# Depthwise-tap building reordered on three engines, clears moved between engines, and 28 warming matmuls, in a window-attention kernel

## The diff under test

Five edits in one kernel. VectorE's second clear (128x3138 words) is dropped and GpSimd clears those words: it now clears four chunks of 784 before it merges the convolution weights, once the batch-norm scale is ready, and the rest behind the merge. The warming transposes go from 20 to 28. On TensorE the first group of taps in a row is built behind the attention of two rows back, not ahead of it. On ScalarE, in rows that build taps, the first half of the next x row is normalised in its place of the other images, ahead of the attention's result and no longer between the two banks of v. ScalarE also reads the attention's result and only then the first group of taps.

```diff
--- before.py
+++ after.py
@@ -59,7 +59,7 @@
     NP = len(PASSES)
     QUARTERS = ((0, 0), (1, 1), (0, 1), (1, 0))
     TAP_GROUPS = -(-T // WB)
-    WARM_UP = 20
+    WARM_UP = 28
 
     ctx = ExitStack()
     with ctx:
@@ -239,7 +239,7 @@
         taps_f32 = taps[:].bitcast(F32)
         TAP_WORDS = (2 * CP * T2 + P - T2) // 2
 
-        DVE_CLEARS, ACT_CLEARS = 3 * (TAP_WORDS // 8), 2 * (TAP_WORDS // 8)
+        DVE_CLEARS, ACT_CLEARS = TAP_WORDS // 8, 2 * (TAP_WORDS // 8)
         CLEAR = TAP_WORDS // 16
 
         def qk_parts(u, g):
@@ -412,11 +412,16 @@
                 one = w7[:, :, WS // 2, WS // 2]
                 nc.gpsimd.tensor_tensor(one, one, ones[:].broadcast_to([P, KC]), ALU.add).then_inc(weff_ready, 1)
 
+            def clear_taps(lo, hi):
+                for at in range(lo, hi, CLEAR):
+                    m = nc.gpsimd.memset(taps_f32[:, at:min(at + CLEAR, hi)], 0.0)
+                m.then_inc(taps_zero, 1)
+
+            half_way = DVE_CLEARS + ACT_CLEARS + 4 * CLEAR
+            pool.wait_ge(bn_ready, 1)
+            clear_taps(DVE_CLEARS + ACT_CLEARS, half_way)
             merge_taps()
-            pool.wait_ge(bn_ready, 1)
-            for lo in range(DVE_CLEARS + ACT_CLEARS, TAP_WORDS, CLEAR):
-                m = nc.gpsimd.memset(taps_f32[:, lo:min(lo + CLEAR, TAP_WORDS)], 0.0)
-            m.then_inc(taps_zero, 1)
+            clear_taps(half_way, TAP_WORDS)
 
             def split_xn(i, r):
                 if r >= 2:
@@ -677,10 +682,10 @@
                     before = 0 if r < N1 else CONV_BEFORE if ahead else CONV_BEFORE_LAST
                     if r < N1 or ahead:
                         project_qk(i, r, (0, 1))
+                    if r >= 2:
+                        attend(i, r - 2)
                     for g in taps_here[0:1]:
                         build_taps(r, g)
-                    if r >= 2:
-                        attend(i, r - 2)
                     if r < N1 or ahead:
                         project_qk(i, r, (2, 3))
                     else:
@@ -827,12 +832,12 @@
                         qk_high(i, r, (0, 1))
                     if i == 0 and r == 1:
                         act.wait_ge(taps_zero, 4)
-                    for g in taps_here[0:1]:
-                        read_taps(g)
-                    if not taps_here and r < N1 and (ahead or r + 2 < N1):
+                    if r < N1 and (ahead or r + 2 < N1):
                         normalise(i, r + 2, (0,))
                     if r >= 2:
                         read_o(i, r - 2)
+                    for g in taps_here[0:1]:
+                        read_taps(g)
                     if r < N1 or ahead:
                         qk_high(i, r, (2, 3))
                     for g in taps_here[1:]:
@@ -844,8 +849,6 @@
                                       UP_OUT).then_inc(weights_hi, 1)
                     if r < N1:
                         v_high(i, r, (0,))
-                        if taps_here and (ahead or r + 2 < N1):
-                            normalise(i, r + 2, (0,))
                         v_high(i, r, (1,))
                         if ahead or r + 2 < N1:
                             normalise(i, r + 2, (1,))
@@ -883,7 +886,7 @@
             vare, root, scale, bias, tmp = (bna[:, n] for n in range(5))
             dve.wait_ge(bn_loaded, 16)
             nc.vector.tensor_tensor(vare, var, consts[:, 0], ALU.add).then_inc(var_ready, 1)
-            nc.vector.memset(taps_f32[:, 0:DVE_CLEARS // 3], 0.0).then_inc(taps_zero, 1)
+            nc.vector.memset(taps_f32[:, 0:DVE_CLEARS], 0.0).then_inc(taps_zero, 1)
             dve.wait_ge(root_ready, 1)
             then(nc.vector.reciprocal(tmp, root))
             then(nc.vector.tensor_tensor(tmp, tmp, vare, ALU.mult))
@@ -893,7 +896,6 @@
             then(nc.vector.tensor_tensor(scale, gamma, tmp, ALU.mult))
             then(nc.vector.tensor_tensor(tmp, mean, scale, ALU.mult))
             nc.vector.tensor_tensor(bias, beta, tmp, ALU.subtract).then_inc(bn_ready, 1)
-            nc.vector.memset(taps_f32[:, DVE_CLEARS // 3:DVE_CLEARS], 0.0).then_inc(taps_zero, 1)
 
             def low(dst, whole, scale, high):
```

## The program it belongs to

```
x: (32, 256, 56, 56) f32; windows of 7x7; 4 heads of 64
x_n = batch_norm(x)                                  # by mean, var, gamma, beta
xw  = windows of x_n                                 # 64 per image
q, k = einsum(w_qk, xw); v = einsum(w_v, xw)         # 1x1 convolutions
attn = softmax(q k^T / 8); x_spa = attn v            # 49x49 per window and head
xc = x_spa * attn_w + conv3(v) * c3_w + conv5(v) * c5_w + conv7(v) * c7_w + v
out = x + einsum(w_proj, xc)                         # depthwise convs stay inside a window
```

## Baseline

| quantity | value |
|---|---|
| time, median of 3 | 546.61 us (545.73 to 548.11) |
| profiled execution, its own time | 546.39 us |
| its span on the slowest core | 544.6 us (cores 538.5 to 544.6) |
| TensorE matmul busy | 506.9 us (93%) |
| VectorE busy | 392.7 us (72%) |
| ScalarE busy | 323.6 us (59%) |
| GpSimd busy | 206.1 us (38%) |
| chain that ended last | PE 72%, DVE 18%, ACT 5%, issue 3% |
| q and k projections (line 509) | 768 matmuls of 392 columns, 144.4 us busy |
| granted TensorE clock, 0 to 20 / 20 to 28 / 28 to 40 / 40 to 105 us | 0.91 / 0.90 / 0.92 / 1.00 |

### Profiler output for the unedited kernel

How to read it: one execution, slowest core, us unless ns; L and a number is a source line. 1 busy time by engine, 2 the same in 40 slices (tenths; PEclk the granted TensorE clock), 3 DMA queues, 4 the chain that set the end, 5 groups by cost and what they waited for, 6 DMA issues and landing times.

```text
span 544.6 us, 24286 instructions; the slowest of 8 cores (538.5 to 544.6 us)
## 1 busy us (share of the span) xinstructions
PE 506.9 (93%) x11098; PEld 397.6 (73%) x11098; DVE 392.7 (72%) x738; ACT 323.6 (59%) x582; POOL 206.1 (38%) x208
## 2 busy tenths in 40 slices
PE   4899999999989999997999999999999999997994
PEld 3567777779757787787866777878975877787872
DVE  7679888855896767672697775775588777664695
ACT  7678888844526776763433777665343666753430
POOL 6624443330643533540444344433245333521130
PEclk9899999998999999998999999999999999999998
DMA  7622221140032323323022223325003211330007
GB/s 183 160 67 66 72 81 33 33 134 21 1 118 58 95 58 117 104 64 117 2 86 64 68 82 78 111 91 151 4 2 119 61 33 34 104 109 4 2 1 237
DMA packets 37046, 41.24 MB, mean 76 GB/s; under 512 B 3664, under 2 KB 32464, under 8 KB 36944
## 3 DMA queue, kind: packets, MB, share of 16 engines
q1 hardware_dynamic: 36944, 39.68, 25.6%
HBM read 13.99 MB, written 12.85 MB: 49 GB/s over the span
## 4 chain that ended last, share of the span: by engine, by line
PE 72%; DVE 18%; ACT 5%; issue 3%; DMA 0%; DVEq 0%
PE ps L509 23%; PE ps L527 13%; PE ps L584 9%; PE ps L610 9%; DVE xb L993 6%; PE ps L552 5%; PE ps L571 4%; PE ps L651 4%; DVE O L978 3%; PE ps L629 2%; DVE Pn L945 2%; ACT taps L798 2%; DVE mx L943 2%; DVE xc L986 1%; PE ps L489 1%
## 5 line engine op out<-in xcount | busy, mean ns | idle before, releaser
L509 PE MATMUL ps<-xn,wqk 128*128 128x392 f16 x768 | 144.4, 338 | 2.5 <-DVE wqk L900 2.0
L438 POOL TENSOR_TENSOR Pn<-Pn,rs 128x392 f32<-128x392 f32 x64 | 53.8, 860 | 203.2 <-DVE rs L954 203.2
L509 PEld LDWEIGHTS ps<-xn,wqk 128*128 128x128 f16 x768 | 70.0, 97 | 56.7 <-issue 6.8
L527 PE MATMUL ps<-wv,xn 128*64 128x128 f16 x3072 | 92.4, 220 | 0.0
L527 PEld LDWEIGHTS ps<-wv,xn 128*64 128x64 f16 x3072 | 86.8, 110 | 5.3 <-issue 4.7
L446 POOL TENSOR_TENSOR xc<-O,xc 128x392 f16<-128x392 f32 x47 | 43.3, 934 | 118.0 <-ACT xc L793 118.0
L651 PE MATMUL ps<-xc,wp 128*128 128x392 f16 x384 | 68.9, 329 | 6.2 <-DVE xb L993 5.8
L900 DVE SCALAR_TENSOR_TENSOR vc<-ps,vc 128x512 f16<-128x512 f32 x64 | 44.1, 689 | 39.7 <-ACT vc L761 39.7
L741 ACT ACTIVATE xf<-xb,bna 128x392 f32<-128x392 f32 x64 | 69.3, 1092 | 0.0
L767 ACT ACTIVATE Pn<-Pn 128x392 f32<-128x392 f32 x64 | 34.5, 539 | 53.9 <-DVE Pn L945 53.9
L761 ACT ACTIVATE vc<-ps 128x512 f16<-128x512 f32 x64 | 38.1, 596 | 46.8 <-PE ps L527 38.5
(11 more groups left out here) (76 smaller groups left out, 677.7 us busy)
## 6 DMA issues: line engine op xcount, KB each, us to landing
kd<-k SPq DMA_DIRECT2D x64, 196.0 KB, 3.0
out_x<-xb SPq DMA_DIRECT2D x12, 784.0 KB, 5.3
xb<-in_x SPq DMA_DIRECT2D x8, 784.0 KB, 8.0
xb<-in_x SPq DMA_DIRECT2D x6, 448.0 KB, 3.5
xb<-in_x SPq DMA_DIRECT2D x6, 336.0 KB, 3.1
out_x<-xb SPq DMA_DIRECT2D x2, 980.0 KB, 5.7
xb<-in_x SPq DMA_DIRECT2D x2, 588.0 KB, 8.2
out_x<-xb SPq DMA_DIRECT2D x2, 588.0 KB, 5.1
```

The source lines that it names most:

```text
L438: nc.gpsimd.tensor_tensor(Pw[:, b], Pw[:, b], rs[:, b].unsqueeze(2).broadcast_to([P, N2, T]), ALU.mult).then_inc(p_ready, 1)
L509: m = nc.tensor.matmul(tokens(qk_parts(0, g)[1]), wqk[:, u, kc, h * P:(h + 1) * P], xn[:, v, r % 2, kc, :, 0:T], start=(n == 0 and kc == 0 ...
L527: m = nc.tensor.matmul(ps[DH * e:DH * (e + 1), bank, j % WB * CP:(j % WB + 1) * CP], xn[:, u, r % 2, kc, j], wv[:, v, kc, e], start=(n == ...
```

## A guess before measuring

While taps are built, a loop through ScalarE, TensorE and VectorE bounds each row, no engine alone. -1.4 - 0.6 + 1.6 - 0.3 = -0.7 us, with the clock's half -1.5 us: 545.1 us, range 542.9 to 547.3.

## On the chip

Run time went up by 0.53%.

Over 19 runs of each, the changed kernel took 550.70 us in the median (547.91 to 599.24) and the kernel before 547.36 us (545.30 to 560.29). The ratio of after to before is 1.0053, 95% interval 1.0029 to 1.0077: slower by 2.9 us (1.6 to 4.2), where 545.1 us and a gain of 1.5 us were forecast. The profiled execution had a span of 547.2 us on its slowest core (539.9 to 547.2 us over the cores), 544.6 us before.

A forecast was written before the change was run, and what follows sets the result against it.

The forecast's parts named there:

- The step that failed: Behind the building of taps everything keeps its order, so what is won or lost there moves the end one for one.
- Rows 2 to 6: Normalising and reading O delay ScalarE's read of the first taps: loss 0.3 us in each of five rows, 1.6 us.
- The second group: Taps in rows 2 to 6: built at 55.51 us, it must wait for a read ending near 56.1 us, 0.6 us later.
- the normalisation taken out from between the banks of v: Rows 2 to 6: the second bank of v, complete some 0.2 us before its read, is all the removal returns.
- Prologue and row 1: Prologue: start 0.4 us sooner, slow stretch gone 1.4 us; 1.4 of 1.8 us survive GpSimd's split. Row 1: 0.6 us more.
- half of 1.6 us: Row 1, second half of the projections: a fast clock gains 1.6 us if it comes, counted half.
- Row 7: Row 7, with a single small group of taps, gains 0.3 us.
- The strongest rival: Added wait 0.7 us a row instead of 0.3, prologue's gain swallowed by GpSimd's split: 548.5 us; slower given 0.08.

The follow-up runs named there:

- the prologue's part alone: Changed kernel without its row part: GpSimd clears ahead of and behind the merge, 28 warming transposes, rows ordered as before; 0.9987 (0.9959 to 1.0014) of the kernel before.
- the rows' part alone: Changed kernel without its prologue part: clears and 20 warming transposes as before, rows ordered as in the change; 1.0018 (0.9988 to 1.0047) of the kernel before.

## Looking back

### Why the prediction was wrong

**What decided.** The kernel became 0.53% slower (2.9 us, 1.6 to 4.2) because TensorE's instructions come late at the end of the first image. They arrive in packets of 16 KB (88 packets, 1.44 MB, on one instruction queue of the slowest core), and one of them fell into the load of the next image's x, two transfers of 784 KB issued from 114 us in the trace of the slowest core. That core was 1.7 us ahead of the slowest core of before (attention at 117.61 us for 119.30 us), and then TensorE stood still from 121.8 to 126.0 us, 4.2 us for 1.1 us before, until the packet that started at 123.57 us was in. Over the eight cores the halt (from the start of one matmul to the start of the next) grew from a median of 1.5 us to 3.7 us, and the stretch around it, from the start of the convolution to the next image's v, from 15.5 to 17.7 us in the mean, +2.2 us. Part of this is the clock: it fell to 1.2 GHz at this place on four cores, where the stretch took 18.5 to 19.8 us, and stayed at 2.4 GHz on the other four, where it took 15.8 to 16.9 us. When the load was moved behind the convolution, the halt was gone from all cores and the stretch took 13.2 us in both kernels; the kernel before then took 0.9830 of its time (0.9806 to 0.9854) and the changed kernel 0.9793 of that same time (0.9772 to 0.9815). Without the collision the change is no loss. The Trainium skill, Runtime: NRT & Kernel Launch, section Instruction fetch mechanics, says that each engine's instruction memory is refilled in 16 KiB blocks of 256 instructions by a DMA queue of its own, at a cost that is mostly hidden. The trace agrees on the size, 16,384 B a packet, and the places where TensorE halted lie 256 instructions apart; on the cost the measurement decides: under a load of x the block was not hidden, and cost up to 4.4 us.

**The step that failed.** The prediction held that everything behind the building of taps keeps its order, so that what is won or lost there moves the end one for one. The order was kept, and the end did not follow: TensorE started row 8, the last before the convolution's main part, 0.5 us sooner than before in the mean of the cores, and the next image 1.7 us later. Eight more warming transposes put 16 more instructions (8 matmuls, 8 weight loads) in front of everything. The borders of the packets therefore fall 16 instructions earlier in the work. In the trace of the changed kernel TensorE came to its 4702nd matmul or weight load 1.2 to 1.3 us after the load was issued, and the next packet slipped in 0.4 to 0.8 us later, as quickly as with the load moved away (0.3 to 0.7 us); before, it took 0.9 to 2.6 us. TensorE came to the 4958th, one block on, 4.4 us after the load was issued, and from there the next packet took 3.4 to 5.2 us to start, on all cores. Before, that took 1.2 to 2.7 us, and with the load moved away 0.9 to 1.4 us. That the border makes the difference in the first image was tested: with the whole change but 20 transposes, the halt had a median of 1.8 us; with the prologue's part alone, and so 28, 3.2 us; with the whole change but the normalisation put back, and so 28, 3.0 us; with the rows' part alone, and so 20, 1.7 us. The time with the whole change but 20 transposes was 1.0003 of before (0.9979 to 1.0027).

**Rows 2 to 6: right in mechanism, too small.** The prediction said that ScalarE, with the normalisation and the read of O ahead of the first taps, would make the second group wait, 0.3 us a row and 1.6 us in all. A row took 12.97 us for 12.51 us, 2.3 us in the five rows. Two terms were mis-sized. The second group was put 0.6 us later; in the traces it starts 4.3 us behind the end of the shift by the maximum before (51.23 to 55.51 us) and 5.0 us after (60.90 to 65.90 us), 0.7 us later. And the normalisation taken out from between the banks of v was to give back 0.2 us by the prediction's reading of the rows, which makes a loss of 0.4 us a row and 2.0 us in all, where its sum took 1.6 us; with rows longer by 0.46 us, it gave back 0.26 us, by difference. That the normalisation's place is the cause was shown by putting it alone back: rows of 12.42 us, and 0.9967 of the time of before (0.9939 to 0.9995).

**Prologue and row 1: right in sign, too large.** 1.4 us were forecast to reach row 1, by a start 0.4 us sooner and a fast clock. From the slowest core of before to the slowest core of after it was 1.3 us (row 1 at 21.88 and 20.54 us), but the mean over the cores was 0.9 us. The projections did run at full clock (24 in 4.24 us for 5.88 us), but GpSimd's split, ready only at 20.5 us, held row 1, as the prediction named. And the slow clock that the forecast wins back was read from one core: of the eight cores of before, four already ran these projections at full clock and started row 1 at 20.9 to 21.3 us, held by the same split, so there was little to win. For row 1 itself 0.6 us and half of 1.6 us were forecast, 1.2 us came. The four cores of before that had the full clock started row 8 at 106.4 to 106.6 us, the other four at 108.1 to 111.6 us, and all cores after at 107.3 to 108.0 us: the change brings the cores that the clock had slowed forward and the others back by about 1 us. With the rows left as before, the prologue's part alone brought row 8 forward by 1.9 us, and the halt took all of it.

**Row 7: right in sign.** A gain of 0.3 us was forecast, 0.7 us came, as TensorE no longer waits there.

**The strongest rival.** The prediction's way to a slower kernel was an added wait of 0.7 us a row with the prologue's gain swallowed. The rows did cost more than forecast, 0.46 us each, but the prologue and row 1 were worth 2.1 us, and by row 8 the changed kernel was ahead in the mean, and by 1.7 us from slowest core to slowest core. The loss arose behind it.

**What stays open.** Why one core's packet starts 3.4 us and another's 5.2 us after the same instruction, behind a load issued at the same distance, was not measured. The load also took longer in the changed kernel, 8.7 to 11.0 us to its last packet for 7.5 to 9.9 us before, and whether that is a cause of the longer halt or comes from cores that reach the load closer together (row 8 started within 0.7 us over the cores, before within 5.2 us) was not separated. A closer meeting alone doesn't make the halt long: with the whole change but 20 transposes, and with the prologue's part alone, row 8 started within 1.7 us over the cores in both, and the halt had a median of 1.8 and of 3.2 us. In the second image the number of transposes doesn't sort the halts: with 20 their medians were 2.4, 2.8 and 3.7 us in three kernels, with 28 2.8 to 2.9 us in three. So the account of the packets' borders is shown for the first image, where the changed kernel lost 2.2 us in the mean, and not for the others, where it lost 0.4 and 0.3 us in the same stretch.

### What to carry to other kernels

A change in one stage can be paid for in another that it doesn't touch: in a long unrolled program, TensorE's instructions are a DMA stream too, so compare the time at which each stage starts in both traces, and look for "issue" in front of a matmul next to a load. A bulk load that is needed late is better issued where TensorE consumes instructions slowly (in the changed kernel with the later load, the slowest core's packets came 9 to 19 us apart behind the convolution and 3.5 to 3.9 us apart in it); here one wait on a semaphore was worth 1.7% to the kernel before, more than the whole change. When works are moved ahead of one another on an engine, count from the event that opens the row to the last one that the next engine needs; a wait removed on TensorE is worth little if the loop closes on ScalarE (without TensorE's 0.58 us wait, and with the normalisation put back, a row took 12.42 us for 12.51 us). And read a slow stretch of the clock on all cores before counting on winning it back.

### What the runs showed of the hardware

- TensorE can run dry of instructions: with two transfers of 784 KB of x in flight, a 16 KB instruction packet of the changed kernel started up to 5.2 us after the instruction at which the block before it was reached; with the load moved away this took 0.9 to 1.4 us. TensorE stood for up to 4.4 us in the first image and up to 3.6 us in the second, and with 20 transposes for up to 5.2 us in the second. With the load moved away no such pause above 0.75 us was left at these places.
- The clock follows on some cores. On the slowest core of the changed kernel the granted clock fell to half, 1.2 GHz, 2.5 us into the halt of 4.18 us, and stayed there for 6.8 us (124.3 to 131.2 us); before, it fell after a halt of 1.12 us, for 3.4 us (122.0 to 125.5 us). At this place it fell on four of eight cores after and on three of eight before, and the length of the halt alone doesn't tell which: a core of the changed kernel that idled 3.6 us kept 2.4 GHz. After 28 transposes in place of 20, with no pause before the projections, the clock of that core stayed at 2.4 GHz from 11.7 us to the halt; before, on the slowest core, it was at 1.2 GHz from 12.8 to 16.2 us, after a pause of 2.0 us, while another core with a pause of 1.86 us kept 2.4 GHz. These first projections were slow on 14 of the 24 cores of the three kernels with 20 transposes, and on none of the 24 with 28.
- The number of instructions in front of a stage changes its time, even where these instructions cost nothing: eight matmuls more in the prologue moved the packets' borders, and the first image's halt, 110 us later, went from a median of 1.8 us to 3.7 us.
